# Attention head sums turned in 32x32 blocks on VectorE instead of on TensorE, with the first modulation vectors as columns and one set of transfers on another queue

### Which function is being tuned?

```python
mod = (silu(c) @ wmod).reshape(B, 6, 1, -1)          # sa, ca, ga, sb, cb, gb
h = layernorm(x) * (1 + ca) + sa
q, k, v = split_heads(h @ in_proj.T); q = q / sqrt(16)
attn = softmax(where(causal, q @ k.T, -inf)) @ v     # per head
x = x + ga * (merge_heads(attn) @ out_proj.T)
h = layernorm(x) * (1 + cb) + sb
h_prev = shift_by_one_token(h)
r = sigmoid((mu_r*h + (1-mu_r)*h_prev) @ W_r)
k = (mu_k*h + (1-mu_k)*h_prev) @ W_k
x = x + gb * (r * (relu(k)**2 @ W_v))
```

### What was edited?

The head sums of pv are now read from PSUM by VectorE with a transpose of 32x32 blocks (128x512), the division runs on the turned tile, and a second block transpose (128x256) writes what out_proj reads. The two TensorE transposes and the two ScalarE copies of each stage are gone, and the rows of the out-projection weights stand in their plain order. This work goes by half of the heads instead of by half of the tokens. The first modulation vectors are computed directly as columns, from weights that are loaded in two transfers and laid out by half of the features, and VectorE writes each half with one operation; the first projection goes over the features in the outer loop. The q stacks of the first stage are issued by ScalarE's DMA queue. The order of all steps is new, with 19 warm steps in place of 22.

```diff
+STACKS_ON_ACT = ((0, 0, 0),)
...
 SCHEDULE = """
-warm 0; fill 0 0 1; warm 1-2; fill 1 0 3; load 0; warm 3-5; fill 1 0 2; warm 6-7; fill 0 0 2; load 5; stats1 0 0;
-warm 8; load 7; warm 9-12; silu; norm1 0 0; warm 13; mod 0; fill 1 1 0; fill 1 0 1; load 8; warm 14; fill 1 0 0;
-xn_t 0 0; mod_t 0; fill 1 1 2; warm 15-16; fill 0 0 3; warm 17-18; fill 0 0 0; warm 19; load 1; load 9; stats1 0 1;
-warm 20; load 3; norm1 0 1; proj 0 1 0; proj 0 0 0; xn_t 0 1; stats1 1 0; norm1 1 0; values 0 0; load 2; proj 0 1 1;
...
-max 3 14; score 2 0 2; max 3 15; head_t 1 0; out_proj 0; max_t 3; score 2 1 0; mask 2 0; score 2 1 1-2; mod_t 1;
-head_t 1 1; pv 2 0 0-1; attn_t 1; mask 2 1; fold 1; score 3 0 0; stats2 0; score 3 0 1; pv 2 1 0-1; score 3 0 2;
-mask 3 0; norm2 0; score 3 0 3-4; head_t 2 0; out_proj 1; head_t 2 1; score 3 0 5; stats2 1; score 3 0 6; score 3 1 0;
-attn_t 2; xn2_t 0; score 3 1 1; pv 3 0 0-1; score 3 1 2-4; norm2 1; mask 3 1; mix 0; xn2_t 1; out_proj 2; stats2 2;
-rec 0; score 3 1 5-6; key 0; mix 1; norm2 2; pv 3 1 0-1; xn2_t 2; value 0; head_t 3 0-1; finish 0; key 1; attn_t 3;
-mix 2; attn_t 4; rec 1; out_proj 3; stats2 3; value 1; out_proj 4; norm2 3; stats2 4; norm2 4; mix 3; key 2; xn2_t 3;
-rec 2; finish 1; xn2_t 4; mix 4; value 2; key 3; rec 3; key 4; value 3; finish 2; rec 4; finish 3; value 4; finish 4
+load 0; warm 0-3; load 4; warm 4; fill 1 0 0; warm 5-8; load 5; fill 0 0 3; load 7; stats1 0 0; warm 9; silu; warm 10;
+load 8; warm 11-14; fill 0 0 1; warm 15-16; fill 1 0 1; fill 1 1 0; xn_t 0 0; norm1 0 0; load 1; fill 0 0 2; mod 0;
+stats1 0 1; fill 1 0 3; load 9; warm 17-18; load 3; fill 1 0 2; load 2; load 6; norm1 0 1; fill 0 0 0; proj 0 1 0;
+proj 0 0 0; stack 0 1 0; xn_t 0 1; stats1 1 0; stack 0 0 0; norm1 1 0; stats1 1 1; values 0 0; proj 0 0 1; proj 0 1 1;
...
+score 1 1 6; max 3 11-13; score 2 0 0; heads 0 1; pv 1 1 0-1; max 3 14; score 2 0 1; max 3 15; out_proj 0; max_t 3;
+stats2 0; heads 1 0; score 2 0 2; score 2 1 0-1; mod_t 1; score 2 1 2; pv 2 0 0-1; score 3 0 0; mask 3 0; score 3 0 1;
+heads 1 1; score 3 0 2; pv 2 1 0-1; score 3 0 3-5; norm2 0; out_proj 1; score 3 0 6; stats2 1; score 3 1 0; heads 2 0;
+score 3 1 1; xn2_t 0; heads 2 1; pv 3 0 0; norm2 1; fold 1; pv 3 0 1; score 3 1 2-3; mix 0; out_proj 2; mask 3 1;
+score 3 1 4-6; stats2 2; heads 3 0; xn2_t 1; key 0; rec 0; pv 3 1 0; norm2 2; mix 1; pv 3 1 1; xn2_t 2; key 1;
+heads 3 1; value 0; out_proj 3; stats2 3; rec 1; finish 0; mix 2; out_proj 4; value 1; key 2; xn2_t 3; norm2 3;
+stats2 4; norm2 4; mix 3; rec 2; xn2_t 4; finish 1; mix 4; value 2; key 3; rec 3; finish 2; key 4; value 3; rec 4;
+finish 3; value 4; finish 4
 """
...
-            "max_t": "dve", "score": "act", "head_t": "dve", "attn_t": "act", "out_proj": "dve", "xn2_t": "act", "key": "act",
+            "max_t": "dve", "score": "act", "out_proj": "dve", "xn2_t": "act", "key": "act",
...
-            plan[opened] = plan[step] = (banks, fills, give(banks, "act"), freed)
+            plan[opened] = plan[step] = (banks, fills, give(banks, "dve"), freed)
...
-        mod1_sb = sb("mod1_sb", [P, EC, 2 * E])
+        mod1_sb = sb("mod1_sb", [P, EC, EC, 2, P])
...
+        def stack_pieces(e, b, which, j):
+
+            s = 2 * b + j
+            at = slice(j * JQ, (j + 1) * JQ)
+            dst = (Qs, Ks)[which][b]
+            e.wait_ge((q_filled, k_filled)[which][b], FILLS)
+            e.wait_ge(hi_ready, proj_at[("proj", b, which, j)] + 1)
+            for k in ((0, 1), (0, 2))[which]:
+                e.dma_start(dst[k:P:4, :, at].bitcast(f32), pieces[:, s % 2, which, 0, :, :])\
+                    .then_inc(stack_loaded[s][which], 16)
+            by, n = PLAN[("proj", b, which, j)][2]
+            e.wait_ge(taken[by], n)
+            k = (2, 1)[which]
+            e.dma_start(dst[k:P:4, :, at].bitcast(f32), pieces[:, s % 2, which, 1, :, :])\
+                .then_inc(stack_loaded[s][which], 16)
...
-                    sp.wait_ge(mod1_loaded, 16)
+                    sp.wait_ge(mod1_loaded[EC - 1], 16)
...
-                elif what == 5:
-                    sp.dma_start(mod1_sb[:, :, :], mod1_w).then_inc(mod1_loaded, 16)
+                elif what < 6:
+                    c = 5 - what
+                    sp.dma_start(mod1_sb[:, c, :, :, :], mod1_w[:, c, :, :, :]).then_inc(mod1_loaded[c], 16)
...
+                if part == 0:
+                    for c in range(EC):
+                        pe.wait_ge(mod1_loaded[c], 16)
+                        bankt = ring[:, PLAN[("mod", 0)][0][c], :]
+                        for k in range(2):
+                            for e in range(EC):
+                                last = mm(bankt[:, B * k:B * (k + 1)], mod1_sb[:, c, e, k, :], sT[:, e, 0:B],
+                                          start=(e == 0), stop=(e == EC - 1))
+                        last.then_inc(filled if c == EC - 1 else first_filled, 1)
+                    return
+                pe.wait_ge(mod2_loaded, 16)
...
+                if proj_at[("proj", b, which, j)] == 0:
+                    for c in range(EC):
+                        if c == EC - 1:
+                            wait_taken("xn_t", b, j)
+                        else:
+                            pe.wait_ge(first_hidden, 1)
+                        for i in range(SL):
+                            last = mm(bankt[:, i * JQ:(i + 1) * JQ], qk_sb[:, which, c, i * P:(i + 1) * P],
+                                      hT[b][:, c, j * JQ:(j + 1) * JQ], start=(c == 0 and i == 0), stop=(c == EC - 1),
+                                      skip_group_check=True)
+                    last.then_inc(filled, 1)
+                    return
...
-            def head_t(s, t):
-                bankt = free_bank(("head_t", s, t))
-                wait_taken("pv", s, OCTETS - 1, 1)
-                for g in range(2 * OCTETS):
-                    last = transpose(bankt[:, g * P:(g + 1) * P], oT[:, g // 2, g % 2, t * P:(t + 1) * P], ident[:, :])
-                last.then_inc(filled, 1)
...
-            def attn_t(c):
-                bankt = free_bank(("attn_t", c))
-                st_, t0, nt = CHUNKS[c]
-                for t in range(nt):
-                    wait_taken("head_t", st_, t0 + t)
-                    for e in range(EC):
-                        last = transpose(bankt[:, (e * nt + t) * P:(e * nt + t + 1) * P], attn[:, t0 + t, e * P:(e + 1) * P],
-                                         ident[:, :])
-                last.then_inc(filled, 1)
...
-                wait_taken("attn_t", c)
+                pe.wait_ge(attn_ready, OCTETS * (CHUNKS[c][0] + 1))
...
-            def pv(s, o, par):
-
-                if par == 0:
-                    return
-                act.wait_ge(pv_full, pv_index(s, o, par) + 1)
-                if s > 0:
-                    act.wait_ge(filled, PLAN[("head_t", s - 1, 1)][1])
-                fn(oT[:, o, :, :].rearrange("p a q -> p (a q)"), ring[:, PLAN[("pv", s, o, par)][0][0], :], ACT.Copy)\
-                    .then_inc(taken["act"], 1)
...
-            def attn_t(c):
-                cols, _, n = chunk(c)[3:]
-                bankt, took = full_bank("attn_t", c)
-                if c > 0:
-                    act.wait_ge(filled, PLAN[("out_proj", last_user(c))][1])
-                fn(aT[:, :, cols], bankt[:, 0:EC * n].rearrange("p (e q) -> p e q", e=EC), ACT.Copy).then_inc(took, 1)
...
+                if part == 0:
+                    dve.wait_ge(unit_ready, 1)
+                    for c in range(EC):
+                        dve.wait_ge(*((filled, PLAN[("mod", 0)][1]) if c == EC - 1 else (first_filled, 1)))
+                        v.scalar_tensor_tensor(out=modc[:, :, c:c + EC + 1:EC],
+                                               in0=ring[:, PLAN[("mod", 0)][0][c], 0:2 * B].rearrange("p (k b) -> p b k", b=B),
+                                               scalar=0.5, in1=unit[:, :].unsqueeze(1).to_broadcast([P, B, 2]),
+                                               op0=ALU.mult, op1=ALU.add)\
+                            .then_inc(taken["dve"] if c == EC - 1 else first_columns, 1)
+                    return
                 bankt, took = full_bank("mod", part)
-                v.tensor_scalar(mod_rows[:, part, :], bankt[:, 0:P], 0.5, None, ALU.mult).then_inc(took, 1)
+                v.tensor_scalar(mod_rows[:, :], bankt[:, 0:P], 0.5, None, ALU.mult).then_inc(took, 1)
...
-            def head_t(s, t):
-
-                bankt, took = full_bank("head_t", s, t)
-                heads = bankt[:, :].rearrange("p (h c) -> p h c", c=CT)
-                v.reciprocal(rec_w[:, t, :], heads[:, :, D]).then_inc(rec_ready, 1)
-                dve.wait_ge(rec_ready, 2 * s + t + 1)
-                if t == 0:
-
-                    for step in ([("xn_t", B - 1, 0), ("xn_t", B - 1, 1)] if s == 0 else [("attn_t", s - 1)]):
-                        dve.wait_ge(filled, PLAN[step][1])
```

(92 more changed lines are left out.)

8 lines of the change are left out of this document (1 added, 7 removed).

### What does the profiler show before the change?

How to read it: one execution, slowest core, us unless ns; L and a number is a source line. 1 busy time by engine, 2 the same in 40 slices (tenths; PEclk the granted TensorE clock), 3 DMA queues, 4 the chain that set the end, 5 groups by cost and what they waited for, 6 DMA issues and landing times.

```text
span 137.7 us, 3271 instructions; the slowest of 8 cores (133.3 to 137.7 us)
## 1 busy us (share of the span) xinstructions
PE 128.2 (93%) x1292; PEld 95.7 (70%) x1292; DVE 97.9 (71%) x189; ACT 80.1 (58%) x117; POOL 43.4 (32%) x74
## 2 busy tenths in 40 slices
PE   6889899977999989998999899999999999999991
PEld 2258688856677646765666667768778779888981
DVE  6645818895399999958889967726795463586863
ACT  6953465760229345189735944799899743515540
POOL 5493022663004511041320661399251300002000
PEclk9999999996899999999999999999999999999999
DMA  3997597940536400069106100000000000100014
GB/s 93 197 171 228 205 276 248 363 135 30 204 121 186 164 0 0 12 208 301 33 5 124 38 0 5 6 4 5 0 0 5 0 0 0 76 2 5 5 71 152
DMA packets 9870, 12.66 MB, mean 92 GB/s; under 512 B 888, under 2 KB 7552, under 8 KB 9728
## 3 DMA queue, kind: packets, MB, share of 16 engines
q1 hardware_dynamic: 9712, 12.46, 30.3%
q10 hardware_dynamic: 144, 0.00, 0.1%
HBM read 4.98 MB, written 1.05 MB: 44 GB/s over the span
## 4 chain that ended last, share of the span: by engine, by line
PE 70%; DVE 16%; DMA 8%; issue 2%; ACT 2%; POOL 1%; SPq 0%; DVEq 0%; ACTq 0%
PE ring L587 18%; PE ring L561 13%; PE ring L479 9%; DVE rmax L867 9%; PE ring L541 8%; PE ring L504 7%; PE ring L614 5%; DMA mod_sb<-mod_w 4%; DMA xin<-x 4%; DVE rmax L859 3%; PE ring L570 3%; PE ring L516 2%; PE ring L579 2%; PE ring L604 1%; ACT PT L696 1%
## 5 line engine op out<-in xcount | busy, mean ns | idle before, releaser
L696 ACT ACTIVATE PT<-ring 128x1024 f32<-128x1024 f32 x40 | 38.7, 1034 | 2.8 <-PE ring L541 2.6
L867 DVE TENSOR_REDUCE rmax<-ring 128x2 f32<-128x768 f32 (+1 forms) x32 | 32.6, 1085 | 4.1 <-PE ring L516 3.9
L1039 POOL TENSOR_SCALAR_AFFINE_SELECT PT<-PT 128x512 f32<-128x512 f32 (+1 forms) x24 | 19.0, 803 | 37.8 <-ACT PT L696 37.8
L504 PE MATMUL ring<-Ks,Qs 64*128 64x256 f32 (+3 forms) x128 | 20.8, 376 | 3.0 <-DVE rmax L859 1.6
L561 PE MATMUL ring<-PT,Va 128*32 128x256 f32 (+1 forms) x384 | 19.4, 346 | 0.1
L541 PE MATMUL ring<-Qs,Ks 64*128 64x256 f32 (+1 forms) x192 | 18.6, 304 | 0.5 <-ACT PT L696 0.2
L1046 POOL TENSOR_TENSOR rs<-nw,powers 128x2 f32<-128x2 f32 (+1 forms) x9 | 6.4, 711 | 34.4 <-DVE nw L796 34.4
L479 PE MATMUL ring<-hT,qk_sb 128*128 128x256 f32 x64 | 17.0, 418 | 0.2 <-ACT hT L662 0.2
L561 PEld LDWEIGHTS ring<-PT,Va 128*32 128x32 f32 x384 | 12.0, 109 | 6.4 <-ACT PT L696 1.0
L541 PEld LDWEIGHTS ring<-Qs,Ks 64*128 64x128 f32 x192 | 13.2, 186 | 4.0 <-issue 1.9
L504 PEld LDWEIGHTS ring<-Ks,Qs 64*128 64x128 f32 x128 | 11.0, 185 | 7.2 <-issue 4.3
(11 more groups left out here) (83 smaller groups left out, 185.1 us busy)
## 6 DMA issues: line engine op xcount, KB each, us to landing
Ks<-post_area SPq DMA_DIRECT2D x12, 256.0 KB, 3.0
Qs<-post_area SPq DMA_DIRECT2D x12, 256.0 KB, 2.7
xin<-x SPq DMA_DIRECT2D x4, 256.0 KB, 5.0
gated_w<-mod_w SPq DMA_DIRECT2D x1, 1024.0 KB, 7.6
late_sb<-late_w SPq DMA_DIRECT2D x4, 256.0 KB, 4.7
out<-post_area SPq DMA_DIRECT2D x3, 256.0 KB, 2.1
mod_sb<-mod_w SPq DMA_DIRECT2D x1, 512.0 KB, 5.9
gate_sb<-gate_rows SPq DMA_DIRECT2D x2, 256.0 KB, 4.5
```

What stands on the lines that cost most here:

```text
L504: mm(ring[:, banks[par], at:at + w], Qs[b][rows, n, q * P:(q + 1) * P], Ks[b][rows, n, 0:w], start=(at == 0), stop=False, skip_group_check ...
L696: fn(PT[:, k % PT_PAIRS, :, :], pair(("score", s, o, v)), ACT.Exp, scale=SCALE).then_inc(taken["act"], 1)
L867: v.tensor_reduce(out=rmax[:, s, qh, n:H:PAIRS], in_=banks[:, :, 0:(qh + 3) * P], axis=AX.X, op=ALU.max)\
L1039: g_.affine_select(out=part, in_=part, compare_op=ALU.is_ge, fill=0.0, base=0, pattern=[[0, 2], [0, heads], [1, P]], channel_multiplier=-1 ...
```

### What were the times without the change?

| | before |
|---|---|
| time, median of 3 | 140.0 us (137.25 to 140.63) |
| profiled execution | 139.46 us, span of the slowest core 137.7 us |
| spans of the cores | 133.3 to 137.7 us |
| granted TensorE clock of the cores | 0.985 to 1.0 |
| TensorE matmuls busy | 128.2 us (93% of the span) |
| VectorE busy | 97.9 us (71%) |
| ScalarE busy | 80.1 us (58%) |
| GpSimd busy | 43.4 us (32%) |
| share of the chain of waits | TensorE 70%, VectorE 16%, DMA 8% |
| DMA | 12.66 MB, mean 92 GB/s |

### What did the forecast say?

TensorE was taken as the bound, its matmuls busy for 93% of the span. Gains of 7.4 + 0.8 + 0.2 less 3.0 us of returned waits gave 5.4 us, so 140.0 becomes 134.6 us, range 131.0 to 138.3.

### Faster or slower?

Run time went up by 8.9%.

| | before | after |
|---|---|---|
| time, median | 139.28 us (137.25 to 140.63, 4 runs) | 150.25 us (149.27 to 150.84, 4 runs) |
| ratio | | 1.0886, 95% interval 1.0769 to 1.1003 |
| span of the slowest core | 137.7 us | 147.5 us |
| granted TensorE clock of the cores | 0.985 to 1.0 | 0.827 to 0.831 on six cores, 0.947 and 0.960 on two |
| TensorE matmuls busy | 128.2 us | 139.7 us |

The kernel became 8.9% slower, though TensorE has 52 matmuls fewer to do. In the other executions behind this median all eight cores, or six of them, show a clock between 0.82 and 0.83; the profiled one has two cores that stayed near full clock until 108 us.

The account below looks back on a forecast made before the run.

Parts of the forecast that it names:

- two short stretches behind waits of TensorE: Stretches at a lower granted clock, like the one near 32 us, brought by more waits; two at 1.6 us each.
- its way to 143 us: Strongest slower case: VectorE limits up to 90 us, all 8 us return, two low-clock stretches follow; slower had chance 0.07.
- The sum: Whole kernel: 7.4 + 0.8 + 0.2 - 3.0 = 5.4 us gained, so 140.0 becomes 134.6 us.
- the removed transposes: After 61 us on TensorE: 32 head-sum transposes (4.8 us) and 16 turning quotients back (2.6 us), 7.4 us gained, nearly all on path.
- the start: Kernel start: 0.8 us gained on the modulation path, plus 0.2 us for the second half of x and the stacks.
- this part as 0.8 us gained: Modulation path at the start loses row scaling (0.29 us), a TensorE transpose and copies with handovers: about 0.8 us gained.
- The waits that come back: New VectorE work returning as TensorE waits: 2.5 us up to 90 us and 0.5 us later, 3.0 us lost.
- VectorE's new operations: Eight block transposes of 128x512 at about 0.65 us and eight of 128x256 at about 0.4 us, some 8 us more.
- the earlier start of the second half of x and the stacks together: Second half of x no longer waits for all modulation weights; with the stacks 0.2 us gained, as TensorE is busy from 12 us.

### Why was the prediction wrong?

**The main cause of the slowdown is TensorE's granted clock.** The changed kernel ran at 0.81 of full speed from 13 to 16 us on to its end, on six to eight cores, where the kernel before runs at 0.985 to 1.0. That is between the engine's two levels of 2.4 and 1.2 GHz. A product of 128x256 took 447 ns in place of 379 ns, and TensorE's busy time rose from 128.2 to 139.7 us with 52 matmuls fewer. Two measurements show that this is the cause. In one execution of the changed kernel on a chip where it mostly kept its clock, two cores at 0.82 and 0.83 took 147.9 and 145.3 us and the six others 134.1 to 136.8 us. And on that chip the same kernel took 139.78 us in the median of 12 executions, beside 139.26 us for the kernel before: a ratio of 0.994 (0.988 to 1.000), against 1.089 and 1.082 in the measurements where at least six cores were at 0.82 to 0.83.

**What brought it on, on the one chip where both were run, is the new computation of the first modulation vectors.** On the chip where the changed kernel took 150.91 us, with four of four executions at 0.82 to 0.83 on all cores, the same kernel with only the modulation made by rows again (and its weights in one load) took 139.5 us, with no core there in three of four executions. So it is this part together with the order and the chip: on another chip only two of 12 executions of the changed kernel had cores there, two each time, and on a third the new start in the old order of steps showed 0.81 only up to 25 to 29 us. The kernel with rows is not safe either: one execution in four had two cores at 0.83 and took 149.35 us, and with matmuls of zeros added one in ten had two cores at 0.83 and two at 0.87 to 0.88 and took 149.53 us. The kernel before had no such core in the 39 executions beside the experiments. What in this part does it was not settled. TensorE makes 16 weight loads of 128 columns of real data there, and on the chip with 150.91 us the first projection started at 9.4 to 10.0 us on the eight cores, with rows at 9.8 to 10.9 us. Twice as many loads of this kind, put into the kernel with rows, brought no lasting low clock in four executions, but on a chip on which the changed kernel had none in most executions.

The Trainium skill, "TensorE: Matmul & The Clock Gate", section "Seeing it yourself", describes a peak-current limit that takes a die to 13/16 of 2.4 GHz, 1.95 GHz, and says that it depends on the data. The level agrees: the windows here show 0.81. The extent agrees only in part: where the head sums alone were changed, all four cores of one die went to 0.81 within 2 us and the other die stayed at 1.0, but in single executions cores 2 and 3, or 4 and 5, had a mean of 0.82 to 0.83 while the other cores of the same die were at 0.97 to 1.0.

**Failed step: the clock was taken as given.** The prediction priced a low clock as two short stretches behind waits of TensorE, at 1.6 us each, as part of its way to 143 us. It had no term for a lower clock that comes while TensorE is busy and stays. That one term is about 11 us (150.91 us against 139.78 us for the same kernel on two chips, where the kernel before took 138.89 and 139.26 us).

**The second miss: 8.4 us of gain were counted ahead of the waits, and TensorE's busy time fell by 3.9 us.** The sum had 7.4 us for the removed transposes and 1.0 us for the start. Core 7 is at or near full clock in both kernels: 133.3 us before and 132.6 us for the changed kernel on the chip where it kept its clock. Its windows before (length, busy time of PE, PEld, DVE, ACT, POOL, clock, DMA share, GB/s):

```profile
45.00:60.00 15.00, 14.60 (x198) 10.39 (x200) 13.02 (x19) 8.86 (x12) 3.59 (x5) 1.00 0.32 107
60.00:75.00 15.00, 13.91 (x200) 9.22 (x202) 13.48 (x17) 10.23 (x13) 4.84 (x5) 1.00 0.20 58
75.00:90.00 15.00, 14.94 (x216) 10.92 (x217) 7.99 (x18) 10.50 (x14) 8.30 (x10) 1.00 0.01 3
90.00:105.00 15.00, 14.98 (x150) 12.08 (x150) 11.02 (x26) 13.34 (x19) 6.27 (x8) 1.00 0.01 2
...
sum 136.00, PE 126.40 PEld 94.65 DVE 97.69 ACT 79.93 POOL 43.46; mean PE 15.80 PEld 11.83 DVE 12.21 ACT 9.99 POOL 5.43
```

and after:

```profile
45.00:60.00 15.00, 13.87 (x187) 9.33 (x186) 13.83 (x20) 7.25 (x9) 4.86 (x7) 1.00 0.56 178
60.00:75.00 15.00, 13.91 (x202) 9.21 (x202) 14.84 (x18) 9.79 (x12) 4.80 (x5) 1.00 0.17 40
75.00:90.00 15.00, 14.24 (x212) 10.12 (x213) 12.70 (x28) 9.71 (x11) 7.88 (x10) 1.00 0.01 3
90.00:105.00 15.00, 13.23 (x135) 10.25 (x136) 12.67 (x31) 11.88 (x16) 6.58 (x8) 1.00 0.01 3
...
sum 136.00, PE 122.48 PEld 90.66 DVE 106.20 ACT 73.36 POOL 44.06; mean PE 15.31 PEld 11.33 DVE 13.27 ACT 9.17 POOL 5.51
```

TensorE's busy time goes from 126.40 to 122.48 us, and the span falls by 0.7 us. The remaining 3.2 us came back as TensorE's idle time. One reason for the small fall is how the 7.4 us were added up. The busy times of TensorE's groups overlap: four of the removed transposes are busy for 0.66 us, and the next matmul starts 0.58 us after the first of them. On this core before all groups add up to 157.7 us where the engine is busy for 126.4 us. From the start of each run of removed transposes to the start of the next matmul the same trace shows 6.3 us in all, not 7.4. Nor did the start give less idle time: TensorE stands for 2.6 us in the first 45 us after, and for 2.4 us before. Another reason is the modulation: 16 matmuls with 2 moving columns each still load 128 columns of weights, 1.8 us, where the rows took 0.6 us and one transpose. The rest of the difference was not worked out.

```profile
L448 PE MATMUL ring<-sT,mod_sb 128*128 128x2 f32 x16 | 1.8, 246 | 0.0
```

The prediction counted this part as 0.8 us gained. For TensorE it is a cost of about 0.9 us, and on the chip where the clock was kept the first projection started later than before on six of the eight cores (by 0.1 to 0.9 us) and 0.3 and 0.6 us earlier on the other two.

**The waits that come back: 3.0 us were forecast, and the mechanism was right, but not the place.** VectorE's new operations cost what was forecast, 0.71 us (0.65 forecast) and 0.45 us (0.4 forecast), about 9.3 us in eight each:

```profile
L896 DVE STREAM_TRANSPOSE oT<-ring 128x512 f32<-128x512 f32 x8 | 5.7, 713 | 3.1 <-PE ring L589 3.0
...
L912 DVE STREAM_TRANSPOSE aT<-norm_area 128x256 f32<-128x256 f32 x8 | 3.6, 446 | 0.7
```

VectorE is busy 14.84 of 15 us from 60 to 75 us after, against 13.48, and 12.70 against 7.99 from 75 to 90 us. The longest waits of core 7's TensorE inside the kernel after (us, times, longest):

```profile
PE ring L625 <- DVE xin L917: 1.7, 1, 1.7
...
PE ring L569 <- ACT PT L715: 1.2, 4, 0.4
PE ring L532 <- DMA Qs<-post_area: 1.0, 1, 1.0
```

In the four windows above TensorE's idle time grows by 1.4 us up to 90 us, where the prediction expected 2.5 us, and by 1.8 us from 90 to 105 us, where it expected 0.5 us. The largest wait is there, behind the chain that leads to the first key product of the channel mix (start, length, what):

```profile
91.91 0.70 DVE xin L917
...
92.64 0.77 DVE st L791 x2
...
94.60 0.45 DVE aT L912
...
100.33 1.67 DVE post_area L944 x4
102.00 0.61 DVE xin L917
...
102.66 1.99 PE ring L625 x8
```

From 91.9 to 102.6 us this chain runs on VectorE: the head sums with their block transposes, the norm of the first chunk and its mixing share one engine, and TensorE runs out of other work and stands for 1.7 us. From 90 to 105 us it is busy 13.23 us, against 14.98 before.

**The stacks of the first stage were counted as a small gain, and were a wait.** The prediction gave 0.2 us of gain to the earlier start of the second half of x and the stacks together. On the chip where the changed kernel kept its clock TensorE waited for the q stacks of the first stage on every core, 0.7 to 3.0 us, where no core of the kernel before waits for q stacks. On the slowest core, core 6, the wait of 3.0 us was followed by the lower clock level:

```profile
20.00:25.00 5.00, 2.04 (x12) 1.51 (x10) 1.36 (x3) 3.19 (x7) 0.00 (x0) 0.88 1.05 349
25.00:30.00 5.00, 5.00 (x31) 3.98 (x30) 2.69 (x3) 0.00 (x0) 0.00 (x0) 0.50 0.59 193
```

So core 7, which waited 1.0 us, shows the changed kernel at its best and not what sets the time. ScalarE's queue is not shown to be the reason. The page after has these landings of the q stacks (KB, us from issue to landing):

```profile
Qs<-post_area SPq DMA_DIRECT2D x9, 256.0 KB, 2.7
...
Qs<-post_area ACTq DMA_DIRECT2D x3, 256.0 KB, 6.7
```

But with these stacks back on the common queue the slowest core still waited 2.8 us for them. That kernel took 139.04 us, 0.991 of before (0.985 to 0.997), against 0.994 with them on ScalarE's queue on the same chip: a small difference inside the intervals. With the new start put into the old order, which took 148.35 us, the wait was 3.6 us on the slowest core though the landing took 3.9 us.

**Head sums alone in the old order gained nothing.** With only them moved to VectorE the kernel took 143.06 us against 138.93 us before on the same chip: a gap of 1.8 us at 61 us in front of late stacks was followed by 5 us at a clock of 0.50. Removing matmuls opened a gap, and the gap cost clock. This is the kind of clock loss that the prediction did name.

So even with the clock held the sum would have missed: 5.4 us were forecast, and on the chip where it was held the ratio of 0.994 (0.988 to 1.000) leaves room for 1.7 us at most, and the medians of all executions differ by 0.5 us the other way.

### What carries over to other kernels?

When a kernel keeps TensorE of all cores busy from start to end, read the granted clock of every core first, and treat the full clock as something that a change elsewhere can lose: here it was worth 8 to 9%, more than any term of the sum. Repeat such a comparison on more than one chip before a part is called slower or faster, since the same program was level with the old one on one chip and 8% behind on another. And work moved from a busy engine to one that is 71% busy should be placed stretch by stretch: the average hid a stretch of 11 us in which VectorE set the pace. The busy time of a group of matmuls is not what its removal gives back: groups overlap (157.7 us of them on an engine busy for 126.4 us), so a removed group is better priced from its start to the start of the next matmul.

### What did the runs show of the hardware?

- The granted clock went to 0.81 while TensorE was busy, at 13 to 16 us, and stayed there to the end of the kernel. On core 3 of the measurement with 150.91 us a gap of 1.9 us in front of the q stacks was followed by a mean of 0.60 from 25 to 30 us, and then by 0.81 again and not by full clock. In other kernels it was given back: after about 6 us with the head sums alone (19 to 25 us), after about 15 us on core 4 of the changed kernel with the modulation by rows (19.5 to 35 us).
- In executions in which only some cores had a mean clock of 0.82 to 0.83, these were one or three whole pairs (of 0 and 1, 2 and 3, 4 and 5, 6 and 7); in one of them another pair stood between, at 0.87 to 0.88. How often it came depended on the chip: four of four executions of one kernel on one chip, two of 12 on another.
- A block transpose of 32x32 on VectorE takes 713 ns for 128x512 fp32 out of PSUM and 446 ns for 128x256 in SBUF, about what elementwise operations of these shapes take (679 and 528 ns). The Trainium skill, "VectorE: DVE Perf Modes", section "The three transpose paths", says that this transpose works in 32x32 blocks only; the layout here makes use of just that.
- A matmul with 2 moving columns still pays for its stationary tile: 16 of them with 128 fp32 columns (8 products in the program, each of which the trace shows twice) took 1.84 us, and 32 took 3.7 us.
